# Layer-norm tiles of the query chunks moved between VectorE's row maxima, and GpSimd's bias additions held until they are done

### What is the reference?

```python
_layernorm(x) = (x - mean) / sqrt(var + 1e-5)          # over the last axis
q, k, v = _layernorm(x) @ Wq.T + bq, ctx @ Wk.T + bk, ctx @ Wv.T + bv    # 16 heads of 16
a = softmax(0.25 * (q k^T * tau + delta))
x = x + (a v) @ Wo.T + bo
top1 = argmax(softmax(_layernorm(x) @ router_w + router_b))
h = _layernorm(x) @ w1[top1] + b1[top1];  a, g = split(h)
x = x + (a * sigmoid(g)) @ w2[top1] + b2[top1]
```

### What was edited?

Statistics and normalisation are cut into functions of one tile (`stats1_tile`, `norm1_tile`), and the loop over the steps calls one tile a step. The rows of chunk 2 move from ahead of DVE's first maximum to steps 2 to 5 of chunk -1, the statistics of chunk 3 to steps 16 to 19 of chunk -1, its rows to steps 5 to 8 of chunk 0. On POOL the value biases now wait for the rows of chunk 2 (`ln1_done`, 3), and the sixteen bias additions for the rows of chunk 3 (`ln1_done`, 4). The query chains begin 2, 5 and 2 steps later and their parts have other offsets; the first half's maxima are turned one step later in every chunk. SP's order is the same, and no instruction is added or removed but for the grouping into tiles.

```diff
-MAX_AT = ((-1, 20), (0, 1))
+MAX_AT = ((-1, 21), (0, 1))
...
-STATS1_AT = {3: (0, 4)}
-NORM1_AT = {3: (0, 6)}
+STATS1_AT = {3: (-1, 16)}
+NORM1_AT = {2: (-1, 2), 3: (0, 5)}
...
-Q_AT = {1: (-1, 2), 2: (-1, 11), 3: (0, 9)}
-TURN_X, PROJECT_0, PROJECT_1, LESS_HIGH_0, LESS_HIGH_1, LESS_MID_0, LESS_MID_1 = 0, 2, 4, 5, 6, 8, 9
+Q_AT = {1: (-1, 4), 2: (-1, 16), 3: (0, 11)}
+TURN_X, PROJECT_0, PROJECT_1, LESS_HIGH_0, LESS_HIGH_1, LESS_MID_0, LESS_MID_1 = 0, 2, 5, 5, 8, 8, 9
...
             def add_bo(t):
-                pool.wait_ge(ln1_done, t // TPC + 1)
                 if t == 0:
+                    pool.wait_ge(ln1_done, CHUNKS)
                     pool.wait_ge(s_bo, 16)
...
             power1(2)
 
+            pool.wait_ge(ln1_done, CHUNKS - 1)
             pool.wait_ge(s_v_inputs, 32)
...
-                for chunk in ln_due(c, i, STATS1_AT):
+                for chunk in ln_due(c, i - TPC + 1, STATS1_AT):
                     power1(chunk)
...
+            def stats1_tile(c, n):
+                if n == 0:
+                    dve.wait_ge(s_x[c], 16)
+                step(dve.bn_stats(stats1[:, TPC * c + n, :], x_sb[:, TPC * c + n, :]))
+
+            def means1(c):
                 settle()
                 for t in range(TPC * c, TPC * (c + 1)):
                     ins = dve.bn_aggr(mv1[:, t, :], stats1[:, t, :])
                 ins.then_inc(ln1_stats, 1)
 
+            def norm1_tile(c, n):
+                if n == 0:
+                    dve.wait_ge(rstd1_done, c + 1)
+                    if c >= 2:
+                        dve.wait_ge(xt_ready, KD * (c - 1))
+                t = TPC * c + n
+                ins = dve.tensor_scalar(xn[:, c % 2, n, :], x_sb[:, t, :], mv1[:, t, 0:1], rstd1[:, t:t + 1],
+                                        ALU.subtract, ALU.mult)
+                if n == TPC - 1:
+                    ins.then_inc(ln1_done, 1)
...
             dve.tensor_scalar(minus_ident_b[:, :], ident, -1.0, None, ALU.mult).then_inc(minus_ready, 1)
-            norm1(2)
             dve.tensor_copy(ident_b, ident).then_inc(ident_ready, 1)
...
-                for chunk in ln_due(c, i, STATS1_AT):
-                    stats1_of(chunk)
-                for chunk in ln_due(c, i, NORM1_AT):
-                    norm1(chunk)
+                for n in range(TPC):
+                    for chunk in ln_due(c, i - n, STATS1_AT):
+                        stats1_tile(chunk, n)
+                        if n == TPC - 1:
+                            means1(chunk)
+                    for chunk in ln_due(c, i - n, NORM1_AT):
+                        norm1_tile(chunk, n)
```

More of the change, by code:

```diff
@@ L1534, in stats1_of @@
                 ins.then_inc(ln1_stats, 1)
-            def norm1(c):
[L1537 to L1544, removed]
+            def norm1_tile(c, n):
[8 more added lines that the diff above has]
+                    ins.then_inc(ln1_done, 1)
+            def stats1_of(c):
+                for n in range(TPC):
+                    stats1_tile(c, n)
+                means1(c)
+            def norm1(c):
+                for n in range(TPC):
+                    norm1_tile(c, n)
             def rest_of_first_q(m):
```

### What did one profiled run look like?

The page is one execution under the profiler, slowest core; times in us unless marked ns, Lnnn a source line. Parts: engine busy times, 40 slices in busy tenths (PEclk is TensorE's granted clock), DMA queues, the critical chain, the costliest instruction groups (busy, mean ns, idle before and its releaser), DMA issues.

```text
span 419.9 us, 8483 instructions
## 1 busy us (share of the span) xinstructions
PE 387.9 (92%) x2828; PEld 279.0 (66%) x2828; DVE 264.7 (63%) x664; ACT 226.9 (54%) x360; POOL 120.1 (29%) x164
## 2 busy tenths in 40 slices
PE   5969789999999899887999999999999999999991
PEld 2745444466565455756977878879788897978870
DVE  4696966777876653873666656566565666656661
ACT  3225547656565466305857656556565564655640
POOL 4082092011010260428887500000000000143432
PEclk9869859999999899969999999999999999999996
DMA  6685494081011465307887505910049000011211
GB/s 219 141 217 111 84 207 171 6 176 69 13 51 54 174 277 170 132 13 227 302 256 235 174 27 189 413 40 12 27 171 420 38 21 25 12 65 47 75 50 38
DMA packets 26165, 54.05 MB, mean 129 GB/s; under 512 B 6726, under 2 KB 16778, under 8 KB 25994
## 3 DMA queue, kind: packets, MB, share of 16 engines
q1 hardware_dynamic: 20954, 41.48, 30.8%
q0 software_dynamic: 3664, 11.19, 8.2%
q10 hardware_dynamic: 1516, 0.99, 1.0%
HBM read 39.20 MB, written 7.01 MB: 110 GB/s over the span
## 4 chain that ended last, share of the span: by engine, by line
PE 77%; DVE 8%; ACT 4%; issue 3%; DMA 2%; ACTq 1%; POOL 1%; SPq 1%; DVEq 0%; POOLq 0%
PE bank L1208 26%; PE bank L1253 12%; PE bank L1232 5%; PE bank L992 4%; PE bank L931 3%; PE bank L1073 3%; PE bank L1260 3%; PE bank L894 3%; PE bank L970 3%; PE bank L982 3%; DVE row_max L1603 2%; PE bank L1048 2%; PE bank L1100 1%; DMA delta_sb<-in_delta_dram 1%; PE bank L870 1%
## 5 line engine op out<-in xcount | busy, mean ns | idle before, releaser
L1208 PEld LDWEIGHTS bank<-slot_io,w_now 128*128 128x128 f32 x1024 | 122.4, 192 | 8.2 <-issue 5.5
L1208 PE MATMUL bank<-slot_io,w_now 128*128 128x128 f32 x1024 | 126.2, 276 | 1.3 <-ACT w_now L1440 0.8
L1872 DVE TENSOR_TENSOR hidden<-bank,b_sb 128x512 f32<-128x512 f32 x64 | 44.2, 691 | 56.3 <-PE bank L1208 56.1
L1440 ACT ACTIVATE w_now<-w_sb 128x1024 f32 x66 | 68.9, 1046 | 10.5 <-issue 10.2
L1453 ACT ACTIVATE gate<-hidden 128x256 f32<-128x256 f32 x76 | 31.6, 415 | 72.4 <-DVE hidden L1872 59.8
L1253 PE MATMUL bank<-w_sb,act_ut 128*128 x256 | 66.9, 384 | 0.0
L1603 DVE TENSOR_REDUCE row_max<-bank 128x3 f32<-128x462 f32 (+1 forms) x96 | 52.9, 579 | 15.4 <-PE bank L931 15.2
L1360 ACT ACTIVATE probs<-bank 128x512 f32<-128x512 f32 x80 | 45.6, 597 | 24.4 <-PE bank L970 14.5
L1253 PEld LDWEIGHTS bank<-w_sb,act_ut 128*128 128x128 f32 x256 | 43.7, 191 | 11.6 <-issue 8.3
L821 POOL DMA_INDIRECT b_lane<-q_parts,lane_row x12 | 11.5, 959 | 111.4 <-DVE hidden L1876 110.2
L699 POOL TENSOR_SCALAR var<-mv 128x1 f32<-128x1 f32 (+2 forms) x18 | 4.2, 233 | 125.2 <-DVE mv L1640 89.6
(11 more groups left out here) (188 smaller groups left out, 534.5 us busy)
## 6 DMA issues: line engine op xcount, KB each, us to landing
w_sb<-in_weights_dram SPq DMA_DIRECT2D x32, 768.0 KB, 6.6
q_stack<-q_split SPq DMA_DIRECT2D x18, 256.0 KB, 5.0
rows<-row_buf SPq DMA_DIRECT2D x17, 256.0 KB, 2.1
x_sb<-in_x_dram SPq DMA_DIRECT2D x4, 512.0 KB, 5.3
b_sb<-in_b_dram SPq DMA_DIRECT2D x1, 1024.0 KB, 7.2
k_stack<-k_split SPq DMA_DIRECT2D x12, 77.0 KB
q_stack<-q_split ACTq DMA_DIRECT2D x6, 128.0 KB, 3.2
q_stack<-q_split SPq DMA_DIRECT2D x6, 128.0 KB, 3.9
```

The source lines that it names most:

```text
L1208: ins = pe.matmul(h_ps[ring(j)][:, P * m:P * (m + 1)], w1_now[:, ring(j), k, P * m:P * (m + 1)], slot_io[:, tile, P * k:P * (k + 1)], star ...
L1440: act.activation(w1_now[:, ring(j), :, :].rearrange("p k n -> p (k n)"), w_sb[:, bass.ds(buffer + experts[number], 1), 0:KD * 2 * HQ].rear ...
L1872: dve.tensor_tensor(hidden[:, ring(j), :, :], h_ps[ring(j)][:, :].rearrange("p (m n) -> p m n", n=P), b1_now.to_broadcast([P, HIDDEN_BLOCK ...
```

### What were the times without the change?

| what | us |
|---|---|
| median of 3 runs | 420.94 (418.73 to 421.57) |
| the profiled execution | 421.68 |
| its span, first to last instruction | 419.9 |
| PE, DVE, ACT, POOL busy in the span | 387.9, 264.7, 226.9, 120.1 |
| stretch of the span that the change touches | about 26 to 80 |

### What happened to the run time?

New time over old: 0.991, so faster.

The changed kernel takes 416.05 us (median of 18 runs, 414.54 to 418.54) against 420.09 (18 runs, 418.47 to 421.57) for the kernel before: a ratio of 0.991 with an interval of 0.989 to 0.993. The forecast was 417.5, and most of its chance lay on a time within 1% of the kernel before, which is where the result lies. The profiled execution took 415.80 us with a span of 414.0. In the changed kernel L932 is the scores, L967 and L971 `scores_t`, L906 `less`, L951 `turn_max`, L1545 the normalised tile, L754 the first value bias; in the runs further down the same lines stand up to three lines off.

What follows compares the result with a forecast made beforehand. PE was taken as the bound, at half clock from 48.30 to 61.95 us with DVE making holes. Steps 22.4 + 1.9 + 0.5 + 0.35 = 25.15 against 28.27, plus 0.3 from the start: 3.4 off 420.94, 417.5 us; range 414.8 to 422.0.

Steps and rivals of the forecast that it cites:

- The 20 steps at full clock: PE from first `scores_t` to step 23 of chunk 1: 22.4 us at full clock, of 28.27 before.
- the turned maxima: Chunk 1: turning the maxima meets ACT one piece too early, adding about 0.35 us; nothing in chunks 2 and 3.
- The price of half clock: In the 20 steps, each us at half clock costs PE 0.35 us.
- How long the clock stays low: After PE's new wait the clock falls and returns after 5.5 us, costing 1.9 us; forecast case, chance 0.40.
- Stays low as long as now: Rival: half clock lasts until 61.95 us as before, costing 4.7 us; time 420.3 us, chance 0.21.
- The clock doesn't fall: Rival: PE's new wait leaves the clock at 1.00, steps 5.0 us less; time 415.6 us, chance 0.27.
- POOL's waits cost nothing: Second load of ones lands at 45.8 us, covered by PE's wait to 47.4; `add_bo` still ends before it is needed.
- the early maxima: Start of the stretch: DVE's first maximum 2.9 us earlier, near 26.3; 0.3 us gained up to the first `scores_t`.
- The cover that I named: PE's new wait of 1.5 us, 45.9 to 47.4, for ACT's middle query piece, hiding the late ones.
- the ones land late: Rival: SP's query DMAs delay the second load past 47.4 us; 2.2 us slower, 423.1 us, chance 0.12.
- The second of POOL's waits: `add_bo` begins behind chunk 3's rows, from about 55 us, done by 67, needed past 80; costs nothing.
- VectorE beside GpSimd: Skill's rule would shorten POOL's biases by some 1.6 us; the prediction went by trace rows, where only VectorE slows.

Runs made afterwards that it cites:

- x5: Changed kernel plus ten matmuls whose results nothing reads on PE just before chunk 1's first score; 413.86 us, ratio 0.987.
- x6: x2 plus seven matmuls whose results nothing reads at the start of step 1 of chunk 0, ahead of the wait for ACT; 411.86 us, ratio 0.984.
- x2: Changed kernel with POOL's three DMAs (minus ones, ones for chunks 1 and 2) issued ahead of its first new wait; 413.99 us, ratio 0.986.
- x7: Changed kernel without POOL's second new wait, so add_bo is held by its own chunk's statistics only; 416.55 us, ratio 0.992.
- x1: Changed kernel without POOL's first new wait, so the value biases no longer wait for the rows of chunk 2; 413.92 us, ratio 0.984.
- y3: Kernel before plus matmuls whose results nothing reads in PE's waits for DVE, before steps 1, 7 and 9 of chunk 0; 418.63 us, ratio 0.998.
- y1: x6 without POOL's second new wait; 413.81 us, ratio 0.985.
- x3: Changed kernel's tiles and POOL waits, but query chains and turned maxima placed as in the kernel before; 418.29 us, ratio 0.995.
- y2: x6 plus fourteen matmuls whose results nothing reads, in PE's wait ahead of the very first score; 413.01 us, ratio 0.984.
- x4: Kernel before with only the changed kernel's query chains, offsets and turned maxima; 419.74 us, ratio 1.001.

### Why was the prediction right, and where it wasn't?

**The 20 steps at full clock: 0.95 us too high.** The base of 22.4 and the additions for the tiles and the turned maxima make 23.25. x5 and x6 show the 20 steps at full clock with everything in them: 22.27 and 22.30. The turned maxima do wait, 0.52 us in all three kernels (at 70.27 in the timeline above), more than the 0.35 that I took. The tiles cost nothing that shows: in x6's steps PE never waits for DVE. So the base was too high by some 0.6 (22.30 - 0.52 = 21.8), and that it equals the measured sum is luck.

**The price of half clock: right.** 23.55 - 22.30 = 1.25 us over the 3.94 from 48.26 to 52.20, 0.32 for each us, where I had 0.35. x2 fits: it is at half clock (window below, 0.53 with its edge) and needs 24.37 for the same steps, 2.07 more over the 6.54 from 46.66 to 53.20, again 0.32.

```profile
46.00:53.20 7.20, 7.10 (x35) 3.56 (x34) 5.28 (x12) 3.50 (x7) 0.00 (x0) 0.53 0.58 140
```

**How long the clock stays low: the right case.** I took 5.5 us and got 6.65, of which 2.7 lie ahead of the first `scores_t`, so that the steps pay 1.25 and not 1.9. The wait behind which it fell was the ones', not the one for ACT that I had there; but in x2, where ACT's 1.47 us is what is left, the clock falls as well and stays low as long (window above). "Stays low as long as now" fell. The Trainium skill, TensorE: Matmul & The Clock Gate (A second HAM failure mode: psum-queue depth-cycling), spoke for that rival: groups of matmuls that cycle through banks with idle bits between them. The cycling is the same in x5 and x6, with the clock at 1.00 throughout, so here it was PE's wait and not the cycling. "The clock doesn't fall" didn't happen either; it is what x5 and x6 make happen.

**"POOL's waits cost nothing": this step failed for the first of them.** It set the landing at 45.8, and it came at 45.51; but it set PE's arrival at chunk 1's first score at 45.9, and PE was there at 42.92 (45.55 - 2.63). Seen against PE's first scores, which removes the 1.6 us that this execution began earlier, three terms were off. PE was there 18.8 us after them, not 20.2; the second load was issued 13.4 us after them, not 14.5; and it took 8.0 us to land, not 5.6. The first two nearly cancel, so the landing is the term that failed. x7 bears that out: there PE comes 20.3 us after its first scores, as forecast, and still waits 2.56, since the load takes 8.6. The 5.6 was read from a load that went before SP's query DMAs; the rival had named them.

PE's early arrival goes with its clock more than with the early maxima. x2 reaches its first `scores_t` after 22.31 us against 23.41 in the kernel before, 1.1 less, but its clock was at 0.50 for 3.4 us less around the first scores, worth 3.4 x 0.32 = 1.1 by the price above, an estimate. x1, with 6.8 us at half clock as in the kernel before, needs 23.21, 0.2 less. So the early maxima are worth 0 to 0.2 by these two, where I took 0.3. The cover that I named, PE's wait for ACT's middle piece, is there and as long as I said: 1.47 us in x2 against 1.5. It is shorter than the wait that it should cover. So the sign of being wrong that I named, PE waiting on a DMA at chunk 1's first score, is there, and so is the condition of the rival "the ones land late", a landing over 7.2 us. The forecast's case and this rival came together, at 1.0 us by x2's stretch and 2.1 by the medians, where the rival had 2.8.

**The start and the steps in one sum.** Predicted -0.3 and -3.1; measured +0.75 and -4.72. The start was wrong by the ones (+1.85, 24.16 against x2's 22.31), and its clock, which no term had, gave back about 1.1; the steps were wrong by 0.95 at full clock and 0.65 of half clock. The two errors have opposite signs, so it is luck that the total came out near: -3.4 predicted, -4.0 measured.

**Clock or waits?** In the steps y3 gives bounds: with VectorE's blocks in place and no half clock left they take 25.71 us, 2.56 less than before, and the changed kernel, with 3.94 us at half clock in them, takes 23.55. So by these traces the clock alone makes at most 2.56 of the 4.72, and the waits that go at least 2.2. The executions might give a second answer, since each has its mean granted clock beside its time. At 0.967 to 0.969 the kernel before took 417.8 to 419.1 us (6 executions, median 418.2), the changed kernel 415.7 to 416.2 (7, median 416.1): 2.1 less at the same clock. Most executions of the kernel before are lower, at 0.952 to 0.960. That would make about half of the 4.0 waits, but it doesn't hold: at 0.963 to 0.965 the difference is 3.5 (3 executions of each), at 0.960 it is 1.0 (9 and 2), and the mean takes in the half clock of the whole span.

**The second of POOL's waits: as predicted for the changed kernel.** It costs nothing that shows (`add_bo` starts at 54.31 and is done by 65.3), and by x7 it brings nothing either. Whether it pays in x6, where DVE has less room, y1 left open.

**VectorE beside GpSimd: the rows were the better guide.** By the Trainium skill, SBUF — State Buffer (Who interferes with whom), POOL's biases should have become shorter once no tile lay beside them. POOL's timeline of the changed kernel (start, length, what, idle before):

```profile
29.23 0.72 POOL L754 TENSOR_TENSOR v_main<-v_tmp,bv_sb 128x256 f32<-128x256 f32 x1 [5.89 <-DVE xn L1545]
...
36.37 0.63 POOL L738 DMA_DIRECT2D k_stack<-in_minus_ones_dram  x1
```

From the first bias to the DMA for the minus ones it needs 7.14 us against 7.27 in the earlier trace rows: 0.13 less, not the 1.6 that I worked out from the rule. The tiles on VectorE are 0.40 beside nothing and up to 0.97 beside POOL's work.

The fastest kernel here is x6_ones_early_fill: 411.86 us, 8.1 less than the 419.99 beside it and 4.2 under the changed kernel's median.

### What carries over to other kernels?

A wait that is added to one engine delays whatever is queued behind it, DMAs included: issue the loads that depend on nothing ahead of the wait (x2: 1.0 us in the stretch, 2.1 by the medians). When a forecast covers a late transfer with another wait, take the landing time from a load beside the same traffic (5.6 us became 8.0 here) and redo when its consumer arrives. Where PE must wait at a known place and the granted clock is at 0.50 behind it, matmuls that nothing reads can be tried there; where another engine was late anyway, the median moved little (y3). And before a difference of 1 or 2 us between two traces is put down to an edit, compare their half clock in the stretches that the edit doesn't reach.

### What did the hardware show beyond that?

- Two loads of 48 KB, issued one behind the other, landed after 2.0 and 5.6 us in the kernel before (2.0 and 5.4 in x1), where they go ahead of SP's six query DMAs of 256 KB, after 2.6 and 5.8 in x3, where they go some 4 us behind the last of these, and after 5.3 and 8.0 in the changed kernel and 5.8 and 8.6 in x7, where they go within 1 us of it. In x2, where they go at 24 us, it was 4.8 and 8.3, and nothing waited. The last query DMA took 9.2 to 9.4 us in the changed kernel, x5 and x7, and 6.0 in x2, x3 and x6, whose ones go at other times. So the long times come together; that one load makes the other long wasn't tried by itself.
- Normalised tiles of up to 0.92 us beside POOL's biases cost x1 nothing that shows against x2: PE has no wait for DVE there, and an instruction that takes twice as long is no loss where nothing waits for it.
- PE's first matmuls of the score steps run at full or at half clock from one profiled execution to the next, with 0 (y2) to 10.2 us (x4) at half clock around them, and PE's first score comes at 23.63 to 25.85 us; a difference of 1 us in the start of two single traces is therefore no evidence for an edit.
